# Last stage: the weighting of the first results and the addition of h, on GpSimd instead of VectorE

## The diff under test

GpSimd gets a piece `weighted`. It waits for a chunk's first results, multiplies each of the four tiles by its weight in place, and adds h to the whole chunk in one instruction. It runs at the place of chunk c+2 in the order in which the store of chunk c-1 follows. VectorE's `gather` now begins with a wait for that sum and goes on from the second results.

```diff
--- before.py
+++ after.py
@@ -1764,7 +1764,7 @@
         rstd = m.sb("rstd", [P, 2, TPC])
         shift = m.sb("shift", [P, TPC])
         s = {n: m.sem(n) for n in (
-            "consts gb0 gb1 eps m1 m2 nm1 q1 sd1 r1 g f nm2 q2 sd2 r2 shift r").split()}
+            "consts gb0 gb1 eps m0 m1 m2 nm1 q1 sd1 r1 g f nm2 q2 sd2 r2 shift r").split()}
         first = (queued["ga0"], queued["ga1"])
         second = (s["gb0"], s["gb1"])
         body = ctx.enter_context(ExitStack())
@@ -1807,7 +1807,17 @@
             def result(c, b):
                 pool.wait_ge(s["r"], TPC * c + TPC)
                 pool.dma_start(rows_of(out, c), tiles_of(ya, c), accum_op=ALU.add).then_inc(queued["results"], 16)
-            chunks((result, 0))
+            def weighted(c, b):
+
+                pool.wait_ge(first[b], 16 * (c // 2 + 1))
+                for t in range(TPC):
+                    wa = weight[:, 0, c * TPC + t:c * TPC + t + 1]
+                    pool.tensor_scalar(tile_of(ya, c, t), tile_of(ya, c, t), wa, 0.0, ALU.mult, ALU.add).then_inc(s["m0"], 1)
+                pool.wait_ge(s["m0"], TPC * (c + 1))
+                pool.tensor_tensor(tiles_of(ya, c), tiles_of(ya, c), h[:, c * TPC:(c + 1) * TPC, 0:D], ALU.add)\
+                    .then_inc(s["m1"], 1)
+
+            chunks((weighted, 2), (result, -1))
             pool.wait_ge(queued["results"], 16 * CHUNKS)
 
         @block.scalar
@@ -1844,16 +1854,11 @@
         @block.vector
         def _(dve):
             def gather(c, b):
-                dve.wait_ge(first[b], 16 * (c // 2 + 1))
-                for t in range(TPC):
-                    wa = weight[:, 0, c * TPC + t:c * TPC + t + 1]
-                    dve.scalar_tensor_tensor(tile_of(ya, c, t), tile_of(ya, c, t), wa, h[:, c * TPC + t, 0:D],
-                                             ALU.mult, ALU.add).then_inc(s["m1"], 1)
+                dve.wait_ge(s["m1"], c + 1)
                 dve.wait_ge(second[b], 16 * (c // 2 + 1))
                 ge(dve, s["nm1"], c)
                 for t in range(TPC):
                     wb = weight[:, 1, c * TPC + t:c * TPC + t + 1]
-                    dve.wait_ge(s["m1"], TPC * c + (t + 1))
                     dve.scalar_tensor_tensor(a[:, b, t], tile_of(yb, c, t), wb, tile_of(ya, c, t), ALU.mult, ALU.add,
                                              accum_out=sums[:, 0, t:t + 1]).then_inc(s["m2"], 1)
                 dve.wait_ge(s["m2"], TPC * (c + 1))
```

## The computation

```python
h = layernorm(x + o, g1, b1)              # 4096 x 256
# topv: the two weights of a row, y[e]: result of expert e
moe = topv[0] * y[first] + topv[1] * y[second]
out = layernorm(h + moe, g2, b2)
x = x + _layernorm(out)                   # no scale or offset
```

## Where the time went without the edit

| what | before |
| --- | --- |
| median time of 3 runs | 2389.55 us |
| the profiled execution's time | 2391.43 us |
| its span | 2389.7 us |
| VectorE busy over the span | 1840.7 us (77%) |
| ScalarE busy over the span | 1494.1 us (63%) |
| GpSimd busy over the span | 606.2 us (25%) |
| 2327 to 2368 us: VectorE, ScalarE, GpSimd busy of 41.00 us | 38.61, 37.08, 6.48 us |
| 2368 to 2390 us: VectorE, ScalarE, GpSimd busy of 22.00 us | 2.47, 7.07, 3.82 us |

### One profiled run, no edit

How to read it: one execution, slowest core, us unless ns; L and a number is a source line. 1 busy time by engine, 2 the same in 40 slices (tenths; PEclk the granted TensorE clock), 3 DMA queues, 4 the chain that set the end, 5 groups by cost and what they waited for, 6 DMA issues and landing times. The chain is left out here.

```text
span 2389.7 us, 50214 instructions
## 1 busy us (share of the span) xinstructions
PE 2102.3 (88%) x19023; PEld 925.4 (39%) x19024; DVE 1840.7 (77%) x2536; ACT 1494.1 (63%) x2105; POOL 606.2 (25%) x738
## 2 busy tenths in 40 slices
PE   7999789999999999999999999999886599999940
PEld 3554422222222222222222222222343498999830
DVE  8877567888889889989999999998775544444446
ACT  5655446676777777777778877788665233333337
POOL 1000023265442343232210000000045333333311
PEclk9999868998999999999999999999887699999975
DMA  3127322335233123211210000002153711111145
GB/s 100 63 81 161 117 39 81 88 125 153 78 119 88 66 84 77 79 65 66 56 61 31 30 18 31 29 4 74 57 178 97 276 50 49 49 49 46 39 154 74
DMA packets 98583, 189.86 MB, mean 79 GB/s; under 512 B 11665, under 2 KB 66580, under 8 KB 96208
## 3 DMA queue, kind: packets, MB, share of 16 engines
q1 hardware_dynamic: 70048, 90.18, 14.1%
q0 software_dynamic: 28336, 96.93, 12.5%
HBM read 86.22 MB, written 100.52 MB: 78 GB/s over the span
## 5 line engine op out<-in xcount | busy, mean ns | idle before, releaser
L1131 ACT ACTIVATE k_raw<-a_R 128x1024 f32<-128x1024 f32 (+3 forms) x1152 | 1090.5, 954 | 401.5 <-PE a_R L1422 374.7
L1194 DVE TENSOR_REDUCE a_mx<-a_R 128x2 f32<-128x1024 f32 (+1 forms) x1024 | 1188.2, 1204 | 116.2 <-PE a_R L1438 60.0
L1467 PE MATMUL a_O<-k_raw 128*17 128x256 f32 (+4 forms) x8960 | 698.0, 384 | 26.9 <-ACT k_raw L1131 17.7
L1438 PE MATMUL a_R<-k_raw,k_ring 48*128 48x512 f16 (+3 forms) x2304 | 437.6, 377 | 54.2 <-DVE a_mx L1194 12.7
L1422 PE MATMUL a_R<-k_ring,k_raw 49*128 49x512 f16 (+3 forms) x2304 | 439.7, 378 | 23.3 <-DVE a_mx L1194 17.0
L1031 POOL TENSOR_SCALAR_AFFINE_SELECT k_raw<-k_raw 128x256 f32<-128x256 f32 x256 | 104.3, 407 | 1029.2 <-ACT k_raw L1131 1027.3
L1422 PEld LDWEIGHTS a_R<-k_ring,k_raw 49*128 49x128 f16 x2304 | 111.5, 93 | 494.0 <-issue 245.0
L1668 ACT ACTIVATE k_ring<-e_H,k_tri 128x256 f32<-128x256 f32 (+1 forms) x312 | 125.0, 452 | 254.5 <-PE e_H L1722 254.2
L1467 PEld LDWEIGHTS a_O<-k_raw 128*17 128x17 f32 x8960 | 152.2, 96 | 292.6 <-issue 229.6
L1438 PEld LDWEIGHTS a_R<-k_raw,k_ring 48*128 48x128 f16 x2304 | 112.1, 94 | 244.7 <-ACT k_raw L1131 160.7
L1722 PE MATMUL e_H<-e_xT,k_raw 128*128 128x256 f16 (+1 forms) x1872 | 201.9, 264 | 1.6 <-issue 1.5
(11 more groups left out here) (239 smaller groups left out, 1591.7 us busy)
## 6 DMA issues: line engine op xcount, KB each, us to landing
places_d<-k_h POOLq DMA_DIRECT2D x45, 780.0 KB, 6.6
k_h<-in_w POOLq DMA_DIRECT2D x16, 1024.0 KB, 6.2
wt_d<-a_parts POOLq DMA_DIRECT2D x16, 1024.0 KB, 4.4
k_raw<-wt_d SPq DMA_DIRECT2D x16, 1024.0 KB, 14.9
e_x<-places_d SPq DMA_DIRECT2D x32, 260.0 KB, 2.8
qk_d<-k_ring SPq DMA_DIRECT2D x8, 1024.0 KB, 4.5
k_ring<-qk_d SPq DMA_DIRECT2D x48, 128.0 KB, 5.4
k_raw<-qk_d SPq DMA_DIRECT2D x48, 128.0 KB, 8.9
```

Source lines behind the costliest of these rows:

```text
L1131: act.activation(Pt[:, n % P_SLOTS, :, c0:], R[:, 2 * slot:2 * slot + 2, c0:], ACT.Exp, scale=HD ** -0.5 / (QK_SCALE * QK_SCALE)).then_inc ...
L1194: dve.tensor_reduce(row.rearrange("p (b a t) -> p b a t", b=2, a=2)[:, :, pr, t], R[:, 2 * slot:2 * slot + 2, 0:width], AX.X, ALU.max).the ...
L1438: mm = pe.matmul(R[:, 2 * slot + b, at:at + width], queries(q)[rows, pair, t * P:(t + 1) * P], Kt[rows, kk, pair, 0:width], start=True, st ...
L1467: mm = pe.matmul(O[h * VW:h * VW + HD + 1, cols], V[:, kk * TPC + j, g * GROUP + h, :], Pt[:, (2 * step + h // 2) % P_SLOTS, h % 2, cols], ...
```

## Forecast, written ahead of the run

GpSimd's weightings and in-order stores were taken to bound the last stage: start 2329.5 us, six weightings, two store waits and 1.3 us give 2388.0 us against 2358.89 us before. The end moves by 29 us to 2419 us, range 2408 to 2431.

## Timing with the edit

Slower: a run takes 1.6% more time than it did.

The change makes the kernel slower: 2427.97 us (median of 4 runs, 2426.92 to 2429.49) against 2389.20 us, a ratio of 1.0158 with a 95% interval of 1.0146 to 1.017.

What follows compares the result with a forecast made beforehand.

Steps and rivals of the forecast that it cites:

- sum: Last stage: 2329.5 + 6 x 5.7 + 2 x (10.2 + 1.3) + 1.3 = 2388.0 us, when the last weighted chunk is ready.
- The side: Whole kernel: slower, chance 0.95; same 0.03, faster 0.02.
- the tail: Work behind VectorE's second results of the last chunk: cannot shrink, so the end moves by 29 us.
- The start: GpSimd in the last stage: weighting starts at 2329.5 us, where VectorE began at about 2310 us.
- VectorE's relief: Last stage: moving 1.66 us a chunk off VectorE gains up to 13 us, but nearly full ScalarE leaves little.
- a flat 10.2 us: GpSimd's store of chunk c waits for ScalarE's normed rows, behind chunk c+2's second results: 10.2 us with the handoff.
- The waits for stores: GpSimd's in-order queue: waits for store 0 and store 2 hold up later weightings, 2 x (10.2 + 1.3) us.

## Afterwards

### Why the prediction was right about the side and the range, and where its sum failed

**The main cause.** The change costs 38.8 us (2389.2 to 2428.0), in two main parts. GpSimd takes up the weighting only behind its loads and its clearing of semaphores, so VectorE gets its first chunk 24.3 us later after the last stage opens with SyncE's first load (33.69 us instead of 9.35). With the loads on SyncE's queue and the clearing at the end, the stage up to its last store became 23.8 us shorter (113.5 to 89.7); the kernel took 2412.0 us, 16.0 less, because the clearing then lengthened the end by 7.9. Of the other 14.3 us against the kernel before (89.7 to 75.3), the weightings' waits behind stores are about 2.4 (3.7 by the medians of the kernel's time): with all stores moved behind the weightings as well, the stage took 87.3. The remaining 12 us, although VectorE has 13.3 us less to do, are VectorE and GpSimd holding each other up: with fills, which read nothing, in place of the weighting and in that same order, the stage took 71.7 us, 15.5 less, and the kernel 2395.0 us, of which 7.7 is the clearing at the end. And the same instructions run idly on GpSimd in the kernel before, once for each of six chunks, cost 13.5 us.

**The side, the range and the tail: right.** 2419 us was forecast with a range of 2408 to 2431; 2427.97 us was measured. The sum had no term for the two engines holding each other up, so that the time fell into its range is in part luck. The stretch behind the last chunk was said not to shrink; it went from 30.8 to 32.1 us.

**The start: nearly right, by two misses that cancel.** The clearing was put at about 3 us and took 5.2. A chunk's weighting was put at 5.7 us; it took 4.3 for the first chunk and 4.8 to 5.4 where VectorE worked beside it. The first weighted chunk was ready 33.7 us after the opening, where the forecast gave 32.5.

**VectorE's relief: rightly discounted, but it turned into more work.** The forecast left little of the 13 us saved because ScalarE is nearly as full. In fact 13.3 us of instructions left VectorE, and its busy time in the stage rose from 56.9 to 61.4 us. The instructions that stayed took 17.7 us more; the forecast had let them keep their durations.

**The step that failed: a flat 10.2 us from a chunk's readiness (weighted, h added) to the store of the chunk two before it.** GpSimd sits in that wait before it weights on. It was 16.4 us for the store of chunk 0 (2342.89 to 2359.29 us) and 13.3 us for that of chunk 2 (2365.15 to 2378.41 us), 9.3 us more in all, close to the forecast's shortfall (29 us against 38.8); the other misses nearly cancel. For the store of chunk 0, VectorE was still at chunks 0 and 1 and reached chunk 2 only at 2349.20 us, 6.3 us after it was ready; from there 10.1 us passed, as forecast. Two 4-element tensor-scalars of 2.18 us, usually 0.17, and a scalar-tensor-tensor of 2.55 us instead of 0.48 had held it, all beside GpSimd's additions. For the store of chunk 2, a 4-element tensor-scalar took 2.18 us instead of 0.17 and four scalar-tensor-tensors 0.67 to 0.69 us instead of 0.48.

**The waits for stores: on the path, but not the price.** The sum charged some 24 us for two waits and the stores' issues. With all stores behind all weightings the kernel took 2427.2 us, 0.8 less than the changed one. GpSimd then weighted without a pause and beside each of its last seven additions an instruction of VectorE was held for about 2 us. The pauses that the stores force on GpSimd are also the time in which VectorE runs at full speed.

### What to carry to other kernels

Before moving elementwise work from VectorE to GpSimd beside it, price what it does to the instructions that stay: here 13.3 us moved away and 17.7 us came back as held instructions, down to 4-element ones. Look at what stands ahead in the receiving engine's queue as well: loads and clearings that cost nothing while the engine only issued transfers set the start of the whole stage. And when a wait is on the path, try the kernel without it before calling it the cost; here its removal was worth 2 us.

### What the runs showed of the hardware that was not expected

- A 4-element tensor-scalar of 0.17 us took 2.18 us beside GpSimd's addition of 128x1024, and 2.90 to 3.82 us in four cases beside nine fills that took 4.2 us together, so it waited through several of them. With the loads moved to SyncE's queue and all stores behind the fills, it took at most 0.48 us beside the same fills in one long run; why is open. Scalar-tensor-tensors with two inputs in SBUF took 2.55 us beside the addition and kept 0.48 us beside the fills. That is the split which the Trainium skill's page "SBUF — State Buffer", section "Who interferes with whom", draws between GpSimd instructions that read and those that only write.
- Beside short GpSimd instructions both engines slow down: VectorE's scalar-tensor-tensors from 0.48 to 0.69 us, and four scalings on GpSimd from 1.85 us to 2.3 to 2.9 us.
- Clearing the earlier stages' semaphores took 5.2 us of GpSimd ahead of the first scaling, and placed behind the last store it lengthened the end by 7.9 us (19.8 against 11.9 us).
